# Graph attention on eight cores: mask slots, a row of scores, sums of x, the first conversion and the first norm change places

## The chip, the cores and the metric

The kernel runs on all 8 NeuronCores of one Trainium2 chip, each core with 512 of the 4096 nodes. No core waits for another. The metric is the device time in microseconds of the slowest core.

## What is computed

```python
ht  = (x @ W) by head                 # x 4096 x 128, 4 heads of 32
src = ht . a[:, :32];  tgt = ht . a[:, 32:]
e   = leaky_relu(src[:, None] + tgt[None, :], 0.01)
e   = where(adj > 0, e, -9e15)        # adj 4096 x 4096 int32
h   = softmax(e) @ ht
out = layernorm(x + h, eps=1e-5)
```

A leaky exponential is one of two products of exponentials, by the sign of src + tgt. So each head needs, for each pair of nodes, one comparison and the adjacency bit, and then matrix products of 0/1 masks with node values that are weighted by exp(tgt - max) or exp(0.01 (tgt - max)).

## The kernel before

Work is cut into 32 groups, each one head and four tiles of 128 neighbours (2048 mask columns on 128 partitions). Groups 0 to 15 take heads 0 and 1 in turn (even groups head 0), groups 16 to 23 head 2, groups 24 to 31 head 3. There is no scheduler: each engine runs the list that is written for it, and semaphores tie the lists.

- **SP** (SyncE) loads x in five pieces, then the eight chunks of adj, 1 MB each, into four slots; chunk k+4 waits until chunk k is converted.
- **PE** (TensorE) makes the row of scores of head 0 (`fill_srow`), then features and tgt of all 32 tiles in 11 fills of three tiles (L654) through three PSUM banks; fill p waits for the copy of fill p-3. Then come `s_place` (L661), the transpose of the maxima (L666), their broadcast (L668), the rows of scores of heads 1 to 3 (L632), 16 idle products that keep the engine in work (L636), and the groups (L680): 16 products with `edges` of 99 columns and 16 with `kmat` of 198. Ahead of group 3 stand the products of the sums of x (L727), one for each sum, with four rows in the trace for the two. Group 16 waits until both banks of head 0 are read (L474).
- **ACT** (ScalarE) copies the fills (L297), sums x over the nodes (L291, `sum_nodes`), takes the exponentials `et` (L305, L306) and then makes comparisons (`compare`, L277), 106 tiles, into mask slots `below`. Slots 0 to 7 are memory of their own; slots 8 to 15 lie on xT, 512 columns of x each, so slot 8 lies on the core's own rows `xoT`, which the rows of scores read.
- **DVE** (VectorE) compares the first tiles of head 0 itself (L381, `BY_VECTOR`, 22 tiles), takes the maximum of tgt (`tmax` L388, `tcol` L392, `tdiff` L396), converts adj to masks (`convert`, L352), splits the weighted values into bf16 parts (L419, L424, three steps a run), makes `kmat` (L368) and reads the sums. The first split waits for `et`. At the end it combines the last head and normalises in two halves.

Which piece of work stands beside which group is a table (`BESIDES`). The tail takes the halves in turn: statistics, moments (L595), the square root on ACT (L323), its inverse (L600), `norm` (L606). The first half of the output is stored by ACT's queue, the second by SP's, each after its norm.

Of the kernel before, what the change touches and what calls it, by code (L numbers as in the profile page):

```python
# [9 lines left out]
def graph_attention_residual_norm(  # L10
# [54 lines left out]
    place_of = {group: g for g, group in enumerate(GROUPS)}  # L65
    last_of = [place_of[h, G - 1] for h in range(H)]

    below_slot = [g // 2 + g % 2 * OWN_CSLOTS for g in range(CSLOTS)]


    run_tiles = [(h, n * 8, n * 8 + 8) for n in range(4) for h in range(2)]
# [16 lines left out]


    BY_VECTOR = tuple(place_of[0, n // GT] * GT + n % GT for n in range(22))  # L90
    BEFORE_TMAX, BEFORE_TCOL, BEFORE_TDIFF = 18, 20, 22

    ES_AT, MEAN_AT, MEAN_READ_AT = 6, 3, 9
    SUMS = ((0, 1024), (1024, 4096))
    SUM_AFTER = 3
    LAST_PIECES = ((0, 2), (2, 3), (3, 4))
    WARM, IDLE = 0, 16

# [15 lines left out]
    with ctx:  # L114
# [143 lines left out]
        def _(act):  # L258
            act.dma_start(wts[:, :], weights).then_inc(w_in, 16)

            def compare(k):
                g, i = k // GT, k % GT
                h, b = GROUPS[g]
                if k == first_own[h]:
                    if h:
                        act.wait_ge(srow_filled, h + 1)
                    else:
                        act.wait_ge(scores_copied, 1)
                if k == first_late:

                    act.wait_ge(proj_filled, FILLS)
                    act.wait_ge(srow_filled, H)
                    act.wait_ge(s_filled, 1)
                    act.wait_ge(x_summed, len(SUMS))
                if g >= CSLOTS and i == 0:
                    act.wait_ge(k_ready, g - CSLOTS + 1)
                nc.scalar.activation(below[g % CSLOTS][:, i * ROWS:(i + 1) * ROWS].bitcast(fp8),  # L277
                                     srow[h] if h else s_negative[:, :], ACT.Sign, bias=t[:, b * GT + i, h:h + 1],
                                     scale=1.0 if h else -1.0, saturate=False).then_inc(below_ready, 1)
# [5 lines left out]
            def sum_nodes(n):  # L285

                first, end = SUMS[n]
                for i in range(XCH):
                    if first <= X_CUTS[i] < end:
                        act.wait_ge(x_in[i], 16)  # L290
                nc.scalar.activation(unread[:, first:end], xT[:, first:end], ACT.Copy,  # L291
                                     accum_out=x_sums[:, n:n + 1]).then_inc(x_summed, 1)

            for p in range(FILLS):
                act.wait_ge(proj_filled, p + 1)
                first, end = fill_tiles(p)
                act.copy(features[:, first:end, :, 0:K].rearrange("p t h k -> p (t h) k"),  # L297
                         fills[p % RING][:, 0:(end - first) * WIDE].rearrange("p (c k) -> p c k", k=K)).then_inc(
                    proj_read, 1)
                if p == SUM_AFTER:  # L300
                    sum_nodes(0)
            act.wait_ge(proj_read, FILLS)
            sum_nodes(1)
            act.wait_ge(tdiff_ready, 1)
            nc.scalar.activation(et[:, :, :, 0], tdiff[:, :, :], ACT.Exp)  # L305
            nc.scalar.activation(et[:, :, :, 1], tdiff[:, :, :], ACT.Exp, scale=0.01).then_inc(et_ready, 1)  # L306
# [22 lines left out]
        def _(dve):  # L329
# [20 lines left out]
            def convert(k):  # L350
                dve.wait_ge(adj_in[k % ASLOTS], 16 * (k // ASLOTS + 1))
                nc.vector.tensor_scalar(edges[:, k, :].bitcast(fp8), adj_rows[:, k % ASLOTS, :], 0.0, EDGE,  # L352
                                        ALU.is_gt, ALU.mult, saturate=False).then_inc(adj_converted, 1)
# [22 lines left out]
            def compare(k):  # L376
                g, i = k // GT, k % GT
                tile = GROUPS[g][1] * GT + i
                dve.wait_ge(proj_read, tile // PER + 1)
                dve.wait_ge(scores_copied, 1)  # L380
                nc.vector.tensor_scalar(below[g][:, i * ROWS:(i + 1) * ROWS].bitcast(fp8),  # L381
                                        s_negative[:, :], t[:, tile, 0:1], 1.0, ALU.is_le, ALU.subtract,
                                        saturate=False).then_inc(below_by_vector, 1)
# [2 lines left out]
                compare(k)  # L386
            dve.wait_ge(proj_read, FILLS)
            nc.vector.tensor_reduce(tmax[:, :], t.rearrange("p t h -> p h t"), AX.X, ALU.max).then_inc(tmax_ready, 1)  # L388
            for k in BY_VECTOR[BEFORE_TMAX:BEFORE_TCOL]:
                compare(k)  # L390
            dve.wait_ge(tmax_filled, 1)
            nc.vector.tensor_reduce(tcol[:, :], tmax_place, AX.X, ALU.max).then_inc(tcol_ready, 1)  # L392
            for k in BY_VECTOR[BEFORE_TCOL:BEFORE_TDIFF]:
                compare(k)
            dve.wait_ge(tall_filled, 1)
            nc.vector.tensor_tensor(tdiff[:, :, :], t, tall_place.unsqueeze(1).broadcast_to([P, T, H]),  # L396
# [1 line left out]
            nc.vector.tensor_copy(tall[:, :], tall_place).then_inc(tall_copied, 1)  # L398
            for k in BY_VECTOR[BEFORE_TDIFF:]:
                compare(k)  # L400
            convert(0)
            dve.wait_ge(et_ready, 1)

            steps = [(*run, part) for run in run_tiles for part in range(PARTS)]
# [216 lines left out]
            invert_deviation(0)  # L621
            add_to_rows(1)
            take_stats(1)
            norm(0)
            take_moments(1)
            invert_deviation(1)
            norm(1)

# [1 line left out]
        def _(pe):  # L630
# [29 lines left out]
            for j in range(NT):  # L660
                last = nc.tensor.matmul(s_place[:, j * H:(j + 1) * H], xoT[:, j * P:(j + 1) * P], wsrc[:, :, 0],  # L661
                                        start=True, stop=True)
            last.then_inc(s_filled, 1)
            pe.wait_ge(consts_ready, 1)
            pe.wait_ge(tmax_ready, 1)
            nc.tensor.transpose(tmax_place, tmax[:, :], ident[:, :]).then_inc(tmax_filled, 1)  # L666
            pe.wait_ge(tcol_ready, 1)
            nc.tensor.matmul(tall_place, tcol[:, :].broadcast_to([H, P]), ident[0:H, 0:H],  # L668
                             start=True, stop=True).then_inc(tall_filled, 1)
            for h in range(1, H):  # L670
                fill_srow(h)

            pe.wait_ge(adj_converted, 1)
# [107 lines left out]
```

## Time and profile before

| | before |
|---|---|
| median of 3 runs | 101.52 us (101.09 to 101.84) |
| profiled execution, its own time | 101.58 us |
| span of its slowest core, core 2 | 99.8 us |
| spans of the eight cores | 98.2 to 99.8 us |
| PE busy on core 2 | 85.1 us |
| DVE, ACT busy | 86.8, 74.7 us |
| adj chunk, issue to landing | median 9.0 us |
| HBM read | 10.88 MB |
| granted clock, core 2, page line of 40 slices | 9 (full) in 39, 5 in the last |

All times of the trace count from the first instruction of the core. PE is the matmul stream, PEld its weight loads, which overlap. The profiled execution takes 1.8 us more than the span of its slowest core. In the 40 slices of the page (2.5 us each) slices 2 to 6 moved 288, 233, 287, 299 and 312 GB/s.

### The profile page before, as it was taken

To read this page: it belongs to the slowest core of one execution; us is meant where nothing else is said; L and a number is where in the kernel's file an instruction comes from. 1 tells how busy PE (TensorE), PEld (TensorE's weight loads), DVE (VectorE), ACT (ScalarE), POOL (GpSimd) and SP (SyncE) were. 2 spreads that over 40 slices of the span, in tenths; PEclk is the share of its full clock that TensorE was granted. 3 is DMA by queue.
4 is the path that set the end of the run, shared out by engine and by line. 5 is a ranking of instruction groups with operands and counts; after the bars stand their busy time and mean duration, and the time that the engine had idled before them with its cause. 6 is when DMAs were issued, how large, how long until landed. Compare 5 with 4: busy or idle time off the path is not lost.

```text
span 99.8 us, 2725 instructions; the slowest of 8 cores (98.2 to 99.8 us)
## 1 busy us (share of the span) xinstructions
PE 85.1 (85%) x1129; PEld 81.2 (81%) x1129; DVE 86.8 (87%) x175; ACT 74.7 (75%) x130; POOL 1.8 (2%) x13
## 2 busy tenths in 40 slices
PE   0089999698899999999999998999999999999100
PEld 0058999547799999999999997999999999999000
DVE  0032999799999999999999999999999999998971
ACT  5001387958999999999999999999999999600110
POOL 6000000000000000000000000000000000000000
PEclk9999999999999999999999999999999999999995
DMA  2999999998809785840000000000000000000003
GB/s 13 288 233 287 299 312 355 328 361 177 351 3 312 154 338 95 309 170 1 7 0 0 0 7 0 0 7 0 0 0 7 0 3 7 0 0 7 0 0 105
DMA packets 2460, 11.32 MB, mean 113 GB/s; under 512 B 272, under 2 KB 656, under 8 KB 1424
## 3 DMA queue, kind: packets, MB, share of 16 engines
q1 hardware_dynamic: 2160, 10.88, 35.1%
q10 hardware_dynamic: 288, 0.26, 0.8%
q8 instruction: 9, 0.15, 0.6%
q14 instruction: 3, 0.02, 0.1%
HBM read 10.88 MB, written 0.26 MB: 112 GB/s over the span
## 4 chain that ended last, share of the span: by engine, by line
PE 76%; DVE 13%; DMA 4%; issue 2%; ACT 1%; DVEq 0%
PE acc L680 64%; PE acc L654 9%; DMA wts<-weights 4%; DVE own_parts L424 3%; PE acc L632 2%; DVE own_parts L419 1%; DVE own_below L381 1%; DVE joined L474 1%; DVE y L606 1%; DVE y L582 1%; ACT features L297 1%; DVE edges L352 1%; DVE kmat L368 1%; PE small L642 1%; DVE joined L562 1%
## 5 line engine op out<-in xcount | busy, mean ns | idle before, releaser
L277 ACT ACTIVATE xT<-srows,features 128x512 fp8e4<-128x512 f32 x64 | 43.0, 1000 | 1.5 <-PE srows L632 1.5
L680 PE MATMUL acc<-own_parts,kmat 128*128 128x198 bf16 (+1 forms) x384 | 35.9, 244 | 0.0
L680 PEld LDWEIGHTS acc<-own_parts,kmat 128*128 128x128 fp8e4 x384 | 31.6, 96 | 0.0
L277 ACT ACTIVATE own_below<-srows,features 128x512 fp8e4<-128x512 f32 x32 | 23.1, 1167 | 0.0
L680 PE MATMUL acc<-own_parts,edges 128*128 128x99 bf16 x320 | 17.9, 207 | 0.8 <-DVE own_parts L424 0.8
L680 PEld LDWEIGHTS acc<-own_parts,edges 128*128 128x128 fp8e4 x320 | 16.4, 96 | 1.2 <-DVE own_parts L424 1.2
L424 DVE TENSOR_TENSOR own_parts<-own_parts 128x528 f32<-128x528 f32 (+1 forms) x20 | 16.3, 815 | 0.3
L680 PE MATMUL acc<-adj_rows,kmat 128*128 128x198 bf16 x128 | 12.8, 251 | 0.0
L297 ACT COPY features<-acc 128x396 f32<-128x396 f32 (+1 forms) x11 | 5.0, 482 | 9.6 <-PE acc L654 9.6
L680 PEld LDWEIGHTS acc<-adj_rows,kmat 128*128 128x128 fp8e4 x128 | 11.2, 97 | 0.0
L368 DVE SCALAR_TENSOR_TENSOR kmat<-xT,edges 128x512 uint32<-128x512 uint32 (+2 forms) x18 | 11.2, 623 | 0.0
L368 DVE SCALAR_TENSOR_TENSOR kmat<-own_below,edges 128x512 uint32<-128x512 uint32 x16 | 11.0, 685 | 0.0
L654 PEld LDWEIGHTS acc<-wx,xT 128*128 128x128 f32 x64 | 9.7, 237 | 1.2 <-issue 1.0
L381 DVE TENSOR_SCALAR own_below<-s_negative,features 128x512 fp8e4<-128x512 f32 x22 | 9.1, 480 | 1.2 <-ACT features L297 1.1
L352 DVE TENSOR_SCALAR edges<-adj_rows 128x2048 fp8e4<-128x2048 int32 x8 | 9.7, 1218 | 0.0
L654 PE MATMUL acc<-wx,xT 128*128 128x132 f32 x64 | 9.7, 324 | 0.0
L419 DVE TENSOR_TENSOR own_parts<-features,et 128x528 f32<-128x528 f32 (+1 forms) x10 | 8.1, 812 | 0.0
L323 ACT ACTIVATE rstd<-moments,eps 128x2 f32<-128x2 f32 x2 | 0.6, 296 | 9.7 <-DVE moments L595 9.7
L680 PE MATMUL acc<-adj_rows,edges 128*128 128x99 bf16 x128 | 7.2, 207 | 0.5 <-issue 0.5
L680 PEld LDWEIGHTS acc<-adj_rows,edges 128*128 128x128 fp8e4 x128 | 6.6, 96 | 0.7 <-issue 0.7
L277 ACT ACTIVATE own_below<-s_negative,features 128x512 fp8e4<-128x512 f32 x10 | 7.0, 911 | 0.0
L424 DVE TENSOR_TENSOR adj_rows<-adj_rows 128x528 f32<-128x528 f32 x8 | 5.6, 704 | 0.1
(72 smaller groups left out, 56.2 us busy)
## 6 DMA issues: line engine op xcount, KB each, us to landing
adj_rows<-adj_t SPq DMA_DIRECT2D x8, 1024.0 KB, 9.0
xT<-x_t SPq DMA_DIRECT2D x3, 512.0 KB, 8.3
xT<-x_t SPq DMA_DIRECT2D x2, 256.0 KB, 4.4
y<-x_own SPq DMA_DIRECT2D x1, 256.0 KB, 8.4
wts<-weights ACTq DMA_DIRECT2D x1, 129.0 KB, 3.9
out<-y ACTq DMA_DIRECT2D x1, 128.0 KB, 1.7
out<-y SPq DMA_DIRECT2D x1, 128.0 KB, 1.7
```

Of the source, the lines that this page charges most:

```text
L277: nc.scalar.activation(below[g % CSLOTS][:, i * ROWS:(i + 1) * ROWS].bitcast(fp8), srow[h] if h else s_negative[:, :], ACT.Sign, bias=t[:, ...
L297: act.copy(features[:, first:end, :, 0:K].rearrange("p t h k -> p (t h) k"), fills[p % RING][:, 0:(end - first) * WIDE].rearrange("p (c k) ...
L352: nc.vector.tensor_scalar(edges[:, k, :].bitcast(fp8), adj_rows[:, k % ASLOTS, :], 0.0, EDGE, ALU.is_gt, ALU.mult, saturate=False).then_in ...
L368: nc.vector.scalar_tensor_tensor(kmat[:, g % KSLOTS, cols].bitcast(u32), below[g % CSLOTS][:, cols].bitcast(u32), BELOW_SHIFT, edges[:, GR ...
L381: nc.vector.tensor_scalar(below[g][:, i * ROWS:(i + 1) * ROWS].bitcast(fp8), s_negative[:, :], t[:, tile, 0:1], 1.0, ALU.is_le, ALU.subtra ...
L419: ins = nc.vector.tensor_tensor(sides[:, :, :, 0, :], features[:, tiles, h, 1:S].unsqueeze(2).broadcast_to([P, end - first, 2, K]), et[:, ...
L424: ins = nc.vector.tensor_tensor(sides[:, :, :, part, :], sides[:, :, :, part - 1, :], upper[:, :, :, part - 1, :, 1], ALU.subtract)
L474: return nc.vector.tensor_reduce(joined[:, h, i * JB:(i + 1) * JB, :, :], view, AX.X, ALU.add)
L562: link_bank(i, nc.vector.tensor_tensor(joined[:, H - 1, rows[i]], joined[:, H - 1, rows[i]], es[:, H - 1, rows[i]].unsqueeze(3).broadcast_ ...
L632: nc.tensor.matmul(srow[h], wsrc[:, h, :], xoT[:, :], start=True, stop=True).then_inc(srow_filled, 1)
L654: last = nc.tensor.matmul(fills[p % RING][:, (z - first) * WIDE:(z - first + 1) * WIDE], xT[:, z * P:(z + 1) * P], wx[:, :, :].rearrange(" ...
L680: return nc.tensor.matmul(sums(h, j)[:, of], masks[:, cols].bitcast(fp8), parts16[h % VSLOTS][:, b * GT + i, 1::2][:, of], start=b == 0 an ...
```

## The change

Six edits, all of order or of size of a piece:

1. Slots of groups with an odd number (of the first 16) are turned by one: group 1 takes slot 9 and group 15 slot 8. The wait for all rows of scores and for `s_place` moves from the first comparison on xT to the one that takes slot 8.
2. PE makes the row of scores of head 1 ahead of the transpose of the maxima.
3. ACT makes one comparison of group 1 (`EARLY`) between the last sum of x and the exponentials.
4. x is summed in four pieces (512, 512, 1024, 2048 columns), the first three after fills 0, 1 and 5; before it was 1024 after fill 3 and 3072 at the end. PE has four products of sums in place of two.
5. DVE compares 20 tiles in place of 22, and ACT the two others. The first chunk of adj is converted right behind `tmax`; it stood behind `tdiff`.
6. In the tail the moments of the second half are taken ahead of the norm of the first.

```diff
@@ -65,7 +65,7 @@
     place_of = {group: g for g, group in enumerate(GROUPS)}
     last_of = [place_of[h, G - 1] for h in range(H)]
 
-    below_slot = [g // 2 + g % 2 * OWN_CSLOTS for g in range(CSLOTS)]
+    below_slot = [g // 2 if g % 2 == 0 else OWN_CSLOTS + (g // 2 + 1) % (CSLOTS - OWN_CSLOTS) for g in range(CSLOTS)]
 
 
     run_tiles = [(h, n * 8, n * 8 + 8) for n in range(4) for h in range(2)]
@@ -87,12 +87,14 @@
                24: "si", 25: "sq", 26: "sy", 27: "rr", 28: "m", 29: "da", 30: "i"}
 
 
-    BY_VECTOR = tuple(place_of[0, n // GT] * GT + n % GT for n in range(22))
-    BEFORE_TMAX, BEFORE_TCOL, BEFORE_TDIFF = 18, 20, 22
+    BY_VECTOR = tuple(place_of[0, n // GT] * GT + n % GT for n in range(20))
+    BEFORE_TMAX, BEFORE_TDIFF = 18, 19
+
+    EARLY = 1
 
     ES_AT, MEAN_AT, MEAN_READ_AT = 6, 3, 9
-    SUMS = ((0, 1024), (1024, 4096))
-    SUM_AFTER = 3
+    SUMS = ((0, 512), (512, 1024), (1024, 2048), (2048, 4096))
+    SUM_AFTER = (0, 1, 5)
     LAST_PIECES = ((0, 2), (2, 3), (3, 4))
     WARM, IDLE = 0, 16
 
@@ -269,9 +271,10 @@
                 if k == first_late:
 
                     act.wait_ge(proj_filled, FILLS)
+                    act.wait_ge(x_summed, len(SUMS))
+                if below_slot[g % CSLOTS] == OWN_CSLOTS and i == 0 and g < CSLOTS:
                     act.wait_ge(srow_filled, H)
                     act.wait_ge(s_filled, 1)
-                    act.wait_ge(x_summed, len(SUMS))
                 if g >= CSLOTS and i == 0:
                     act.wait_ge(k_ready, g - CSLOTS + 1)
                 nc.scalar.activation(below[g % CSLOTS][:, i * ROWS:(i + 1) * ROWS].bitcast(fp8),
@@ -297,10 +300,12 @@
                 act.copy(features[:, first:end, :, 0:K].rearrange("p t h k -> p (t h) k"),
                          fills[p % RING][:, 0:(end - first) * WIDE].rearrange("p (c k) -> p c k", k=K)).then_inc(
                     proj_read, 1)
-                if p == SUM_AFTER:
-                    sum_nodes(0)
+                if p in SUM_AFTER:
+                    sum_nodes(SUM_AFTER.index(p))
             act.wait_ge(proj_read, FILLS)
-            sum_nodes(1)
+            sum_nodes(len(SUM_AFTER))
+            for _ in range(EARLY):
+                compare(own_tiles.pop(0))
             act.wait_ge(tdiff_ready, 1)
             nc.scalar.activation(et[:, :, :, 0], tdiff[:, :, :], ACT.Exp)
             nc.scalar.activation(et[:, :, :, 1], tdiff[:, :, :], ACT.Exp, scale=0.01).then_inc(et_ready, 1)
@@ -386,11 +391,10 @@
                 compare(k)
             dve.wait_ge(proj_read, FILLS)
             nc.vector.tensor_reduce(tmax[:, :], t.rearrange("p t h -> p h t"), AX.X, ALU.max).then_inc(tmax_ready, 1)
-            for k in BY_VECTOR[BEFORE_TMAX:BEFORE_TCOL]:
-                compare(k)
+            convert(0)
             dve.wait_ge(tmax_filled, 1)
             nc.vector.tensor_reduce(tcol[:, :], tmax_place, AX.X, ALU.max).then_inc(tcol_ready, 1)
-            for k in BY_VECTOR[BEFORE_TCOL:BEFORE_TDIFF]:
+            for k in BY_VECTOR[BEFORE_TMAX:BEFORE_TDIFF]:
                 compare(k)
             dve.wait_ge(tall_filled, 1)
             nc.vector.tensor_tensor(tdiff[:, :, :], t, tall_place.unsqueeze(1).broadcast_to([P, T, H]),
@@ -398,7 +402,6 @@
             nc.vector.tensor_copy(tall[:, :], tall_place).then_inc(tall_copied, 1)
             for k in BY_VECTOR[BEFORE_TDIFF:]:
                 compare(k)
-            convert(0)
             dve.wait_ge(et_ready, 1)
 
             steps = [(*run, part) for run in run_tiles for part in range(PARTS)]
@@ -621,8 +624,8 @@
             invert_deviation(0)
             add_to_rows(1)
             take_stats(1)
+            take_moments(1)
             norm(0)
-            take_moments(1)
             invert_deviation(1)
             norm(1)
 
@@ -661,13 +664,14 @@
                 last = nc.tensor.matmul(s_place[:, j * H:(j + 1) * H], xoT[:, j * P:(j + 1) * P], wsrc[:, :, 0],
                                         start=True, stop=True)
             last.then_inc(s_filled, 1)
+            fill_srow(1)
             pe.wait_ge(consts_ready, 1)
             pe.wait_ge(tmax_ready, 1)
             nc.tensor.transpose(tmax_place, tmax[:, :], ident[:, :]).then_inc(tmax_filled, 1)
             pe.wait_ge(tcol_ready, 1)
             nc.tensor.matmul(tall_place, tcol[:, :].broadcast_to([H, P]), ident[0:H, 0:H],
                              start=True, stop=True).then_inc(tall_filled, 1)
-            for h in range(1, H):
+            for h in range(2, H):
                 fill_srow(h)
 
             pe.wait_ge(adj_converted, 1)
```

PE between the last fill and the groups, before (`srows` are the rows of scores of heads 1 to 3):

```order
L661 MATMUL small<-wsrc,xT 128x4 x3
L666 MATMUL small<-ident,tmax 4x128 [waits tmax_ready,consts_ready]
L668 MATMUL small<-ident,tcol 128x4 [waits tcol_ready]
L632 MATMUL srows<-xT,wsrc 128x512 x3
L636 MATMUL acc<-ones 128x128 [waits adj_converted]
```

and in the change:

```order
L664 MATMUL small<-wsrc,xT 128x4 x3
L635 MATMUL srows<-xT,wsrc 128x512
L670 MATMUL small<-ident,tmax 4x128 [waits tmax_ready,consts_ready]
L672 MATMUL small<-ident,tcol 128x4 [waits tcol_ready]
L635 MATMUL srows<-xT,wsrc 128x512 x2
L639 MATMUL acc<-ones 128x128 [waits adj_converted]
```

One of the three rows of scores moved ahead of the transpose.

DVE from the maximum to the first split, before:

```order
L388 TENSOR_REDUCE tmax<-features 128x4 [waits proj_read]
L381 TENSOR_SCALAR own_below<-s_negative,features 128x512 [waits scores_copied,proj_read] x2
L392 TENSOR_REDUCE tcol<-small 4x1 [waits tmax_filled]
L381 TENSOR_SCALAR own_below<-s_negative,features 128x512 [waits scores_copied,proj_read] x2
L396 TENSOR_TENSOR tdiff<-features,small 128x128 [waits tall_filled]
L398 COPY tall<-small 128x4
L352 TENSOR_SCALAR edges<-adj_rows 128x2048 [waits adj_in0]
L419 TENSOR_TENSOR own_parts<-features,et 128x16x33 [waits consts_ready,et_ready]
```

and in the change:

```order
L393 TENSOR_REDUCE tmax<-features 128x4 [waits proj_read]
L357 TENSOR_SCALAR edges<-adj_rows 128x2048 [waits adj_in0]
L396 TENSOR_REDUCE tcol<-small 4x1 [waits tmax_filled]
L386 TENSOR_SCALAR own_below<-s_negative,features 128x512 [waits scores_copied,proj_read]
L400 TENSOR_TENSOR tdiff<-features,small 128x128 [waits tall_filled]
L402 COPY tall<-small 128x4
L386 TENSOR_SCALAR own_below<-s_negative,features 128x512 [waits scores_copied,proj_read]
L422 TENSOR_TENSOR own_parts<-features,et 128x16x33 [waits consts_ready,et_ready]
```

The conversion moved between `tmax` and `tcol`, and two of the four comparisons are gone.

DVE at the end of the tail, before:

```order
L589 BN_STATS stats<-y 128x6 [waits dve_chain]
L589 BN_STATS stats<-y 128x6
L606 TENSOR_SCALAR y<-y,moments,rstd 128x128 [waits dve_chain,moments_ready]
L606 TENSOR_SCALAR y<-y,moments,rstd 128x128
L595 BN_AGGR moments<-stats 128x2 [waits dve_chain]
L595 BN_AGGR moments<-stats 128x2
L600 RECIPROCAL rstd<-rstd 128x2 [waits deviation_ready]
```

and in the change:

```order
L592 BN_STATS stats<-y 128x6 [waits dve_chain]
L592 BN_STATS stats<-y 128x6
L598 BN_AGGR moments<-stats 128x2 [waits dve_chain]
L598 BN_AGGR moments<-stats 128x2
L609 TENSOR_SCALAR y<-y,moments,rstd 128x128 [waits dve_chain,moments_ready]
L609 TENSOR_SCALAR y<-y,moments,rstd 128x128
L603 RECIPROCAL rstd<-rstd 128x2 [waits deviation_ready]
```

The two moments moved ahead of the two norms.

## Rows read from the trace of the kernel before

**Rows 1.** The cores: span and mean granted clock of TensorE.

```profile
core 6: 99.2 us, clock 0.960
```

**Rows 2.** Chain that ended last, core 2: start us, us, what.

```profile
26.66 4.58 PE acc L680 x64
31.23 0.47 PE small L727 x4
31.70 28.30 PE acc L680 x416
60.00 0.47 issue
60.47 30.70 PE acc L680 x480
```

**Rows 3.** Timeline before group 16, core 2: start us, us, engine.

```profile
59.33 1.04 DVE L474 TENSOR_REDUCE joined<-acc 128x132 f32<-128x396 f32 x2
...
60.44 0.78 PEld L680 LDWEIGHTS acc<-adj_rows,edges 128*128 128x128 fp8e4 x16 [0.68 <-issue]
```

**Rows 4.** Core 2: stretch, its us, PE, PEld, DVE, ACT, POOL busy, PEclk, DMA.

```profile
31.20:45.00 13.80, 13.80 (x206) 13.79 (x205) 13.70 (x20) 13.80 (x25) 0.00 (x0) 1.00 0.70 230
```

**Rows 5.** Timeline from the fills to the first split, core 2.

```profile
14.91 2.55 PEld L654 LDWEIGHTS acc<-wx,xT 128*128 128x128 f32 x22 [0.18 <-ACT features L297]
...
17.50 0.95 PE L661 MATMUL small<-wsrc,xT 128*128 128x4 f32 x8
...
18.11 0.38 DVE L388 TENSOR_REDUCE tmax<-features 128x4 f32<-128x128 f32 x1 [0.62 <-ACT features L297]
18.41 0.88 DVE L381 TENSOR_SCALAR own_below<-s_negative,features 128x512 fp8e4<-128x512 f32 x2
...
18.64 0.27 PE L666 MATMUL small<-ident,tmax 128*4 128x128 f32 x1 [0.19 <-DVE tmax L388]
19.19 0.27 DVE L392 TENSOR_REDUCE tcol<-small 4x1 f32<-4x128 f32 x1
...
19.52 0.38 PE L668 MATMUL small<-ident,tcol 4*128 4x4 f32 x2 [0.61 <-DVE tcol L392]
...
19.83 2.84 PE L632 MATMUL srows<-xT,wsrc 128*128 128x512 f32 x6
20.18 0.38 DVE L396 TENSOR_TENSOR tdiff<-features,small 128x128 f32<-128x128 f32 x1
...
20.56 1.20 DVE L352 TENSOR_SCALAR edges<-adj_rows 128x2048 fp8e4<-128x2048 int32 x1
...
21.07 0.31 ACT L306 ACTIVATE et<-tdiff 128x128 f32<-128x128 f32 x1
...
21.69 0.69 DVE L419 TENSOR_TENSOR own_parts<-features,et 128x528 f32<-128x528 f32 x1
```

**Rows 6.** Line of the sums, core 2: ns min/median/max, starts.

```profile
L291 ACT ACTIVATE unread<-xT x2: 1062/1914/2767, 13.3 to 18.1; 128x1024 bf16<-128x1024 f32 x1, 128x3072 bf16<-128x3072 f32 x1
```

**Rows 7.** Timeline of the tail, core 2.

```profile
95.41 0.29 DVE L589 BATCH_NORM_STATS2 stats<-y 128x6 f32<-128x32 f32 x2
95.61 0.59 DVE L606 TENSOR_SCALAR y<-y,moments,rstd 128x128 f32<-128x128 f32 x2
96.11 0.28 DVE L595 BATCH_NORM_AGGREGATE moments<-stats 128x2 f32<-128x12 f32 x2
96.42 0.30 ACT L323 ACTIVATE rstd<-moments,eps 128x2 f32<-128x2 f32 x1 [1.76 <-DVE moments L595]
...
97.02 0.60 DVE L606 TENSOR_SCALAR y<-y,moments,rstd 128x128 f32<-128x128 f32 x2
```

**Rows 8.** Timeline of core 6, the three rows of scores.

```profile
18.71 4.54 PE L632 MATMUL srows<-xT,wsrc 128*128 128x512 f32 x6
```

**Rows 9.** Core 6 by stretch, columns as in Rows 4.

```profile
16.10:19.50 3.40, 2.20 (x14) 1.61 (x13) 3.40 (x12) 3.35 (x5) 0.00 (x0) 1.00 1.04 328
19.60:22.90 3.30, 3.30 (x5) 1.14 (x4) 3.30 (x8) 0.40 (x2) 0.00 (x0) 0.50 1.03 325
```

## The prediction

> **What bounds the kernel now.** Read the cores first. Core 2 sets the span with 99.8 us; core 6 comes next at 99.2, with the lowest mean granted clock [rows 1]. The sum below is made on core 2, against the profiled execution's own 101.58 us, which stands 0.06 us over the median of 101.52.
>
> Then the chain of waits of core 2 [rows 2]. From 26.66 us to the tail it is almost all PE: 416 products take 28.30 us, which is 13 groups of 32 at 2.18 us, and 480 more take 30.70 us. There are two things between them. Ahead of group 3 stand 0.47 us of products of sums. Ahead of group 16 PE stands idle for 0.47 us. The timeline shows who is waited for there: DVE reads the two banks of head 0 from 59.33 us on for 1.04 us, and PE's next weight load starts at 60.44, right behind it [rows 3]. DVE has next to no gap from its first split at 21.69 us up to that place: 13.70 busy of 13.80 us in the stretch from 31.2 to 45.0 [rows 4]. So PE has no work to lose: whatever starts DVE's first split earlier by some amount moves group 1 and group 16 by the same amount, and with them the end. The time is decided in three places: the way to the first split, the idle place ahead of group 16, and the tail.
>
> Last, the timeline from the last fill to the first split [rows 5]. On DVE nothing waits from tmax at 18.11 to the split at 21.69. That is 3.58 us: tmax 0.30 (to the next start), two comparisons 0.78, tcol 0.20, two comparisons 0.79, tdiff and the copy of tall 0.38, the conversion 1.13. The exponentials end at 21.38, 0.31 us ahead of the split, so DVE's own work is late there, and the chain tmax, PE, tcol, PE, tdiff, ACT has slack.
>
> **Part 1: DVE's work around the maximum.** Two comparisons leave, 0.79 us. Without waits the split would start at 20.90. The chain through PE and ACT now decides, so I follow it. It begins at tmax as before, 18.11 to 18.49. PE ends the products of L661 at 18.45 and then makes one row of scores: six records in 2.84 us, start to start 0.89 us for a row's two records (19.83 to the idle products at 22.50, a third of it). So the transpose starts not at 18.64 but at about 18.37 + 0.89 = 19.26, and ends 0.27 later at 19.53. DVE's conversion starts where the comparisons did, at 18.41, and leaves DVE free at 19.54. The two meet: tcol starts at 19.60 where it started at 19.19. From tcol to the second product is 0.33 (19.19 to 19.52), so 19.93, then 0.38 to 20.31, and tdiff starts at 20.36 and ends at 20.74; it was 20.18 to 20.56. The comparisons beside it, 0.39 each, fit into its waits.
>
> The exponentials then start at 20.78. The two took 0.51 us from the start of the first (0.31 before the end, and 0.20 between the starts: they end at 21.38 [rows 5]). So they end at 21.30, and the split starts at 21.36. The gain is 21.69 - 21.36 = 0.33 us. The bounds: 0.79 if the chain never were late, and 0 if the row of scores ahead of the transpose and the hand-overs take 0.33 us more than above. I take 0.33, since each of its pieces has a row.
>
> The conversion needs adj's first chunk at 18.41. It comes fourth in size behind 2.1 MB of x in one queue: at the 233 to 312 GB/s of the page's slices 3.2 MB are in by about 14 us, an estimate. Its cover is over 4 us. SP's load of the fifth chunk, which waits for this conversion, also leaves 2 us earlier; nobody waits for it before the three chunks ahead of it are converted.
>
> **Part 2: ACT.** The sum of 1024 columns took 1062 ns and that of 3072 took 2767 [rows 6], so 0.833 ns a column, and 2048 columns take 1.91 us. The last sum starts at 18.11 as before and lets the next piece start at 20.02, not at 20.87. In the gap of 0.76 us before tdiff is there, ACT makes its early comparison (0.68 us alone, 0.57 from start to start), and its row of scores is ready by 19.53. It ends about 20.75, so `et` is hardly held; 0 to 0.1 us. The other three sums cost 0.2 us more each in fixed time. The first two lie in waits of ACT for fills. The third, 1.05 us with its read, stands after fill 5 in place of fill 3's. Before, it held PE's fill 7 by 0.18 us [rows 5]. Now fill 7 is free and fill 9 waits for the copy of fill 6, which ends at about 16.25, where fill 9 started before (14.91 + 1.35 = 16.26). So the last copy ends where it did; I take 0, between -0.18 and +0.2.
>
> ACT gets two more comparisons, 1.2 us, but starts its long run at about 21.2 instead of 22.8 with one made. It stays as far ahead of DVE. The slots cost nothing: the wait for all rows of scores stands now at group 15.
>
> **Part 3: PE's products of sums.** Two more products, 0.47 us [rows 2]. They lie in the chain from group 3 on, but PE idles 0.47 to 0.68 us ahead of group 16 (its own idle time and that of its weight loads [rows 2, 3]), and DVE does not wait for PE there. PE reaches group 16 at 60.00 - 0.33 + 0.47 = 60.14, and DVE releases it at 60.44 - 0.33 = 60.11. So the products cost 0, at most 0.03. If that cover is gone they cost 0.47.
>
> **Part 4: the tail.** Statistics end at 95.70. Before, the two norms came next (95.61), then the moments (96.11), then ACT's root 96.42 to 96.72, and the last norm at 97.02 [rows 7]. Now the moments can start at 95.73, end at 96.01, and the root runs 96.04 to 96.34 beside the norms, which take DVE from 95.92 to 96.42. The inverse follows there at once and the last norm at 96.69: 0.33 us earlier. The first half's store leaves 0.3 us later (norm ends 96.51, not 96.20) but still before the second's. Bounds: with moments, both norms and the 0.30 from the root's end to the norm all in a row, 0.28 + 0.59 + 0.30 = 1.17 us behind the statistics instead of 1.32, the gain is 0.15; with the norms wholly beside the root, 0.28 + 0.30 + 0.30 + 0.06, it is 0.38.
>
> **Sum.** 101.58 - 0.33 - 0.33 + 0 = 100.92 us.
>
> **The rivals.**
>
> *A: the start gains nothing.* The transpose waits behind a row of scores, and the chain through tcol and tall is now as late as DVE's own work was. What speaks for it: the slack was only 0.31 us and the row takes 0.6 of it. Against: the conversion fills the same time. It needs 0.33 us more than the rows say. Then 101.58 - 0.33 = 101.25.
>
> *B: the sums' products show.* The idle place ahead of group 16 covers them only if DVE is as late as now. If DVE gains more than PE (or another wait of PE goes), 0.47 is paid: 100.92 + 0.47 = 101.4.
>
> *C: slower, by TensorE's clock.* On core 6 (core 3 was alike) the granted clock was 0.50, the 1.2 GHz level, from 19.6 to 22.9 us, after a stretch (16.1 to 19.5) in which PE was busy 2.20 of 3.40 us [rows 9]. The six records of the rows of scores took 4.54 us there [rows 8] instead of 2.84: 1.70 us. The change moves a row of scores out of the stretch ahead of group 0, so PE, which stood 0.39 us there, stands about 0.6. If the clock of core 2 falls over the first groups, 1.70 us are lost on PE and only 0.2 of them are hidden ahead of group 16 (0.68 - 0.47): 100.92 + 1.50 = 102.4. It decides from the point at which the fall begins after 22 us and not before. Against it: the page's clock line of core 2 stands at 9 in all slices but the last, the stand of 0.39 us included. The Trainium skill, "TensorE: Matmul & The Clock Gate", section "HAM oscillation — how this bites in real kernels", has waits between short bursts of products send TensorE back to half rate, so that each next burst starts cold; by that rule it would be this rival's time, and the trace agrees only for the stretch before 19.6 us, which the change fills.
>
> *D: faster, by the same clock.* The row that moves ahead fills just the stretch after which core 6 fell, 0.89 us more work in it. If in usual executions the slowest core is one that fell, its loss goes too. Core 6 stood 0.6 us below core 2 with its fall [rows 1]; with that again, 100.92 - 0.6 = 100.3.
>
> **How the numbers follow.** The forecast (100.6 to 101.2) gets 0.60, A 0.16, B 0.08, C 0.06, D 0.10. The predicted time is 100.9. The range of 100.3 to 101.5 leaves out C and the lower half of D. One per cent is 1.02 us, about what a measurement of this kernel can tell from no change. Faster by more takes less than 100.5: most of D and a little of the forecast, 0.14. Slower by more takes over 102.5, the upper half of C, 0.04. Within it 0.82.
>
> **What would show it.** In the changed trace of the slowest core: first split 3.2 to 3.3 us after tmax starts (3.58 before); transpose 1.1 to 1.2 us after tmax's start (0.53 before); no DVE wait between conversion and tcol over 0.1 us; the exponentials right behind tdiff; the idle place ahead of group 16 under 0.1 us on PE; eight rows of L731 in about 0.94 us; last norm 1.3 us after the last statistics (1.6 before); no half clock at 19.6 us on early cores. I am wrong if copies of the fills end later relative to the first fill, if group 16 starts later relative to the split than 38.8 us, or if a core shows the lower clock after 22 us.

## The result and the profile after

| | before | after |
|---|---|---|
| median of 10 executions | 101.24 us | 100.49 us |
| lowest to highest | 100.93 to 101.84 | 99.81 to 100.85 |
| profiled execution, own time | 101.58 us | 100.51 us |
| span of its slowest core | 99.8 us (core 2) | 98.8 us (core 5) |

The ratio is 0.9927 with an interval of 0.9905 to 0.9950: 0.75 us less, with 0.5 to 1.0 inside the interval. The prediction had 0.66 less, from 101.58 to 100.92. Its starting point, one execution, lies 0.34 above the median of ten, and that is most of the distance between 100.92 and the measured 100.49.

In some executions the cores of a die, or of both, show a lower granted clock (about 0.82) and the time is near 109 us; every time, ratio and count in this document, of the experiments too, is of the executions without it.

The cores of the profiled execution after, as in [rows 1]:

```profile
core 2: 97.2 us, clock 0.982
...
core 5: 98.8 us, clock 0.990
```

Between the two slowest cores lie 1.0 us, more than between the medians. For 0.35 of it tmax simply starts earlier, 17.76 against 18.11 us. Among the eight cores of the profile before, this start lay anywhere from 16.4 to 18.1 us, so two single cores are no measure of the change up to there. What moves it, beside the start of the fills, is when TensorE's clock rises, which is seen in the trace as the point at which the pace of the fills doubles: 12.26 us on core 2 before, 11.52 on core 5 after. Where it comes late, tmax starts 0.03 us behind the last copy; where it comes early, DVE's comparisons are the last to end ahead of tmax. These are the late and the early cores below. The fills themselves did not get slower: on core 5 after, the pace doubles 3.58 us behind the first fill and tmax starts 9.82 behind it, and on core 7 of e1_tail_only, whose start is that of the kernel before, the two are 3.60 and 9.82. From tmax on, the cores of one kernel whose clock held agree within 0.1 us, and there the comparison is made.

The timeline of core 5 around the maximum, after (start us, us, engine), which answers to [rows 5]:

```profile
15.91 1.20 PEld L657 LDWEIGHTS acc<-wx,xT 128*128 128x128 f32 x10 [0.18 <-ACT features L300]
...
17.76 1.91 ACT L294 ACTIVATE unread<-xT 128x2048 bf16<-128x2048 f32 x1
17.76 0.38 DVE L393 TENSOR_REDUCE tmax<-features 128x4 f32<-128x128 f32 x1 [0.38 <-ACT features L300]
...
18.06 1.22 DVE L357 TENSOR_SCALAR edges<-adj_rows 128x2048 fp8e4<-128x2048 int32 x1
...
18.90 0.27 PE L670 MATMUL small<-ident,tmax 128*4 128x128 f32 x1
19.21 0.28 DVE L396 TENSOR_REDUCE tcol<-small 4x1 f32<-4x128 f32 x1
...
19.54 0.38 PE L672 MATMUL small<-ident,tcol 4*128 4x4 f32 x2 [0.37 <-DVE tcol L396]
...
19.88 0.69 ACT L280 ACTIVATE xT<-srows,features 128x512 fp8e4<-128x512 f32 x1
19.96 0.40 DVE L400 TENSOR_TENSOR tdiff<-features,small 128x128 f32<-128x128 f32 x1
...
20.46 0.31 ACT L310 ACTIVATE et<-tdiff 128x128 f32<-128x128 f32 x1
...
21.01 0.71 DVE L422 TENSOR_TENSOR own_parts<-features,et 128x528 f32<-128x528 f32 x1 [0.19 <-ACT et L311]
```

Count from tmax, 17.76. The transpose starts 1.14 later (0.53 before), held by the row of scores. But tcol starts at 1.45, right when the conversion leaves DVE free, tdiff at 2.20, the exponentials at 2.70 and the first split at 3.25, where it was 3.58. The split now waits 0.19 us for the exponentials: DVE's own work is no longer last. ACT's early comparison starts at 19.88, 0.11 us behind the end of the accumulator's read that follows the last sum, and holds the exponentials to 20.46, 0.10 behind the end of tdiff. PE's stall by a copy is still 0.18 us (15.91), only two fills later than before.

The chain that ended last, core 5 after, in order of time, which answers to [rows 2]:

```profile
26.00 4.58 PE acc L684 x64
30.58 0.91 PE small L731 x8
31.49 28.30 PE acc L684 x416
59.79 0.03 issue
59.81 30.70 PE acc L684 x480
```

The products of sums (now eight rows in the trace in place of four) went from 0.47 to 0.91 us, and the idle time ahead of group 16 went from 0.47 to 0.03. The timeline there, after, as in [rows 3]:

```profile
58.67 1.04 DVE L477 TENSOR_REDUCE joined<-acc 128x132 f32<-128x396 f32 x2
...
59.78 0.77 PEld L684 LDWEIGHTS acc<-adj_rows,edges 128*128 128x128 fp8e4 x16 [0.24 <-issue]
```

From the first split to group 16 it is 38.80 us, before 38.78. PE's added work is gone in its idle time, and the stretches of 28.30 and 30.70 us are the same to 0.01.

The tail of core 5 after, as in [rows 7]:

```profile
94.75 0.29 DVE L592 BATCH_NORM_STATS2 stats<-y 128x6 f32<-128x32 f32 x2
95.08 0.28 DVE L598 BATCH_NORM_AGGREGATE moments<-stats 128x2 f32<-128x12 f32 x2
95.27 0.55 DVE L609 TENSOR_SCALAR y<-y,moments,rstd 128x128 f32<-128x128 f32 x2
95.39 0.30 ACT L328 ACTIVATE rstd<-moments,eps 128x2 f32<-128x2 f32 x1 [1.38 <-DVE moments L598]
...
96.01 0.60 DVE L609 TENSOR_SCALAR y<-y,moments,rstd 128x128 f32<-128x128 f32 x2
```

From the start of the last statistics to the last norm it is 1.26 us, before 1.61. ACT's root (95.39 to 95.69) runs beside the norms.

So the profile gives 0.33 at the first split and 0.35 in the tail on core 5, together 0.68, of the 0.75 between the medians. Over the cores the way from tmax to the split is 3.15 to 3.25, so up to 0.42 where the clock rose early.

### The profile page after: what moved, and what is told of

Same layout as the page of the kernel before. It is cut to its first block, busy times and chain, and to the rows that moved or that the text cites. A ratio compares the mean times of both kernels' runs of the same rounds, so it can differ in the third digit from the quotient of the medians.

```text
span 98.8 us, 2732 instructions; the slowest of 8 cores (97.2 to 98.8 us)
## 1 busy us (share of the span) xinstructions
PE 85.1 (86%) x1133; PEld 81.1 (82%) x1133; DVE 86.1 (87%) x173; ACT 76.3 (77%) x136; POOL 1.8 (2%) x13
## 4 chain that ended last, share of the span: by engine, by line
PE 77%; DVE 10%; ACT 4%; DMA 4%; issue 2%; DVEq 0%; ACTq 0%
PE acc L684 64%; PE acc L657 9%; DMA wts<-weights 4%; DVE own_parts L427 3%; PE acc L635 2%; ACT unread L294 2%; DVE joined L477 1%; PE small L731 1%; DVE y L585 1%; ACT features L300 1%; DVE y L609 1%; ACT xT L280 1%; DVE own_parts L422 1%; DVE kmat L373 1%; PE small L645 1%
## 5 line engine op out<-in xcount | busy, mean ns | idle before, releaser
L684 PEld LDWEIGHTS acc<-own_parts,edges 128*128 128x128 fp8e4 x320 | 16.4, 96 | 1.3 <-DVE own_parts L427 1.3
L386 DVE TENSOR_SCALAR own_below<-s_negative,features 128x512 fp8e4<-128x512 f32 x20 | 8.2, 481 | 1.2 <-ACT features L300 1.1
L280 ACT ACTIVATE own_below<-s_negative,features 128x512 fp8e4<-128x512 f32 x12 | 8.2, 892 | 0.0
```

The source lines that it names most:

```text
L684: return nc.tensor.matmul(sums(h, j)[:, of], masks[:, cols].bitcast(fp8), parts16[h % VSLOTS][:, b * GT + i, 1::2][:, of], start=b == 0 an ...
```

## The experiments

All were compared with the kernel before on the same chip, e1 to e4 on one and e5 to e10 on another. A clock that fell is one that stood at 0.50 for a while around the rows of scores. "Split" is the start of the first split counted from tmax.

| | split, us | split to group 16 | statistics to norm | ratio to before (interval) |
|---|---|---|---|---|
| before | 3.57 to 3.58 | 38.78 | 1.61 | 1 |
| the change | 3.15 to 3.25 | 38.80 | 1.26 | 0.9927 (0.9905 to 0.9950) |
| e1_tail_only | 3.57 to 3.59 | 38.77 | 1.25 | 0.9979 (0.9951 to 1.0007) |
| e2_products_twice_before | 3.58 | 38.77 | 1.61 | 0.9996 (0.9979 to 1.0014) |
| e3_products_twice_after | 3.25 | 39.51 | 1.26 | none |
| e4_row_behind | 3.14 to 3.16 | 38.79 | 1.25 | 0.9947 (0.9921 to 0.9972) |
| e5_convert_behind | 4.11 | 38.79 | 1.25 | 1.0040 (1.0025 to 1.0055) |
| e6_no_early | 3.15 to 3.18 | 38.81 | 1.26 | 0.9940 (0.9918 to 0.9963) |
| e7_convert_ahead | 2.55 to 2.57 | 38.80 | 1.25 | 0.9876 (0.9860 to 0.9892) |
| e8_ahead_and_kept_busy | 2.66 to 2.68 | 38.80 | 1.25 | 0.9909 (0.9887 to 0.9931) |
| e9_two_sums | 4.10 | 38.80 | 1.25 | 1.0013 (0.9987 to 1.0039) |
| e10_two_sums_no_early | 3.31 | 38.80 | 1.25 | 0.9923 (0.9896 to 0.9949) |

The columns of durations are of cores whose clock held; for e5, e9 and e10 the split is that of late cores (the earliest have 3.8, 3.6 and 3.15). Only two executions of e4 count, and one of e3, 101.46 us, so e3 has no ratio; the rows of e3 are from core 0 of another execution, whose own clock held.

**e1_tail_only: the tail alone.**

```diff
+            take_moments(1)
             norm(0)
-            take_moments(1)
```

> The kernel before with the tail edit alone: the moments of the second half ahead of the norm of the first. My theory (part 4 of the prediction): last norm 1.26 us after the last statistics start, 1.61 before; 0.35 us less, so a ratio of about 0.9965. First split 3.58 us after tmax, as before. Rival: the end is set by the first half's store, which now leaves later; then the last norm moves and the time does not.

Measured: 1.25 us on all eight cores instead of 1.61, so the norm is 0.36 us earlier, and the spans end with it. The time alone can't settle it: 0.9979 fits 0.9965 and, at the edge of its interval, 1. The rival is against the trace: on core 7 the last norm starts at 96.10 and the span ends at 98.9, 2.8 us behind, as in the kernel before (97.02 and 99.8). The first half's store leaves later and the end does not, so it does not set the end.

**e2_products_twice_before: PE's added products in the kernel before.**

```diff
-                    for n in range(len(SUMS)):
+                    for _ in range(2):
+                        for n in range(len(SUMS)):
...
```

(`...` marks lines left out, here the same product, indented.)

> The kernel before with the two products of the sums of x made twice over (same values), which is PE's extra work of the change and nothing else. Theory (part 3): PE idles 0.47 to 0.68 us ahead of group 16, which covers the 0.47: group 16 starts 38.8 us after the first split as before, idle there about 0, ratio 1.000. Rival B: not covered, group 16 starts at 39.25, ratio 1.005.

Core 2, timeline at the products and at group 16:

```profile
30.79 1.07 PE L728 MATMUL small<-wts,x_sums 128*128 128x128 f32 x8
```

```profile
59.03 1.04 DVE L474 TENSOR_REDUCE joined<-acc 128x132 f32<-128x396 f32 x2
...
60.14 0.77 PEld L680 LDWEIGHTS acc<-adj_rows,edges 128*128 128x128 fp8e4 x16 [0.22 <-issue]
```

The eight records took 1.07 us where the four took 0.63, and group 16 still starts 38.77 us after the split. PE's weight loads waited 0.22 us there; it was 0.68 in the same place of the kernel before. The cover is real, and rival B's 0.47 is not paid.

**e3_products_twice_after: the same once more, in the change.** The edit is the same.

> The changed kernel with its four products of sums made twice over: eight more records, 0.91 us. Theory (part 3): the cover is used up (0.03 us of idle left, 0.24 on the weight loads), so nearly all shows: group 16 starts 39.5 to 39.7 us after the first split, ratio to the change 1.007 to 1.009, about 101.3 us. Rival: PE's work there never counts, since DVE sets the pace: 38.8 and 100.5.

```profile
30.58 1.97 PE L732 MATMUL small<-wts,x_sums 128*128 128x128 f32 x16
```

```profile
60.69 0.80 PE L684 MATMUL acc<-adj_rows,edges 128*128 128x99 bf16 x14
```

Core 0 (first split at 21.18): group 16 starts 39.51 us after it, 0.71 later than in the change, and no idle time stands in the row. Eight more records cost 0.91, of which 0.20 is still hidden, about the 0.24 of idle weight loads. So the products of sums are free here while that idle time lasts, and at full price from there. The time, 101.46 in one execution, is near the 101.3 expected.

**e4_row_behind: the row of scores behind the maximum again.**

```diff
-    EARLY = 1
+    EARLY = 0
-            fill_srow(1)
             pe.wait_ge(consts_ready, 1)
...
-            for h in range(2, H):
+            for h in range(1, H):
                 fill_srow(h)
```

> The changed kernel with the row of scores of head 1 made behind the maximum again, and so without ACT's early comparison. Theory: DVE's conversion decides tcol, not the transpose; the transpose starts 0.53 us after tmax instead of 1.14, but tcol only 0.05 to 0.3 earlier, and the first split 3.15 to 3.2 us after tmax against 3.15 to 3.25. The time is the same on cores whose clock holds. Theory on the clock: on cores whose clock rises early (9.2 to 9.4 us), it falls again at about 19.5, as on cores 3 and 6 of before, since PE's work leaves that stretch. Rival A: the row ahead of the transpose is what limits, and the split comes 0.3 us or more earlier than in the change.

Core 0, timeline around the maximum (tmax at 17.00), then busy time by stretch:

```profile
17.52 0.27 PE L669 MATMUL small<-ident,tmax 128*4 128x128 f32 x1 [0.29 <-DVE tmax L393]
18.42 0.27 DVE L396 TENSOR_REDUCE tcol<-small 4x1 f32<-4x128 f32 x1
...
19.05 0.30 PEld L635 LDWEIGHTS srows<-xT,wsrc 128*128 128x128 f32 x2
```

```profile
16.80:20.10 3.30, 2.05 (x10) 1.28 (x10) 3.14 (x8) 2.57 (x5) 0.00 (x0) 1.00 1.02 328
20.20:23.50 3.30, 3.30 (x6) 1.05 (x6) 3.30 (x8) 3.28 (x6) 0.00 (x0) 0.50 1.03 348
```

The transpose starts 0.52 after tmax instead of 1.14, and tcol 1.42 instead of 1.45. So the row ahead of the transpose costs 0.03 us, and rival A, which needs 0.33, is out. What it buys is in the second fence. On this core the clock, up since about 10 us, fell to 0.50 after a stretch in which PE was busy 2.05 of 3.30 us, and the rows of scores took 4.44 us. From the split to the last statistics this core needs 74.84 us, the unfallen cores 73.72: 1.1 us. In the two executions that count (100.54 and 100.80 us) a fallen core was the slowest, in one of them level with an unfallen one. I had put no price on a fall in the expectation.

Counted over all executions (a core whose mean granted clock is under 0.97): before 123 of 376 cores fell. In 6 of the 47 executions a fallen core alone was the slowest, in 4 more it was level with an unfallen one. In the change 0 of 80 fell, in e4 5 of 16.

**e5_convert_behind: the conversion behind tdiff again.**

```diff
-            convert(0)
             dve.wait_ge(tmax_filled, 1)
...
             for k in BY_VECTOR[BEFORE_TDIFF:]:
                 compare(k)
+            convert(0)
```

> The changed kernel with one thing undone: DVE converts adj's first chunk behind tdiff and the comparisons again. Theory: DVE's 1.13 us of conversion now stand on the path. tcol waits for the transpose (1.45 us after tmax, as now), tdiff at 2.20 as now, then 0.38, a comparison 0.39 and 1.13, so the first split comes 4.1 us after tmax instead of 3.25; with ratio to the kernel before about 1.002 (0.5 lost at the start, 0.35 won in the tail). Rival: the conversion's place is free, since the chain through PE and ACT decides; 3.25 and the time of the change.

Core 7, tmax at 17.82:

```profile
19.26 0.28 DVE L395 TENSOR_REDUCE tcol<-small 4x1 f32<-4x128 f32 x1 [1.06 <-PE small L670]
...
20.79 1.22 DVE L357 TENSOR_SCALAR edges<-adj_rows 128x2048 fp8e4<-128x2048 int32 x1
...
21.92 0.70 DVE L422 TENSOR_TENSOR own_parts<-features,et 128x528 f32<-128x528 f32 x1
```

DVE stands 1.06 us for the transpose, which the conversion filled in the change, and converts later on the path. Split 4.10, 0.85 more than in the change. Without the move of the conversion the rest of the change costs 0.5 us at the start, so the start's gain needs it. It needs the other half of edit 5 too, by the rows and not by a run: before, DVE worked without a wait from tmax to the split [rows 5], so turning its pieces round with all four comparisons kept would gain nothing. That was not tried.

This run also shows the transpose by itself: with no conversion ahead of it, tcol still starts 1.44 us after tmax.

**e6_no_early: no early comparison.** Edit: `EARLY = 0`.

> The changed kernel without ACT's early comparison, all else kept. Theory: the early comparison holds the exponentials by 0.06 to 0.10 us on cores whose clock rose late (2.70 us after tmax, where tdiff would allow 2.63) and not on early ones, so the first split comes 3.15 us after tmax on all cores, 0.1 earlier on the slowest; the time is 0 to 0.1 us less, under what can be measured. PE's row ahead of the transpose stays, so no core's clock falls at 19 us. Rival: ACT's long run of comparisons gets late without it and DVE waits for masks, 0.3 us or more.

Measured: 3.18 on the cores that had 3.25, and nothing to be told in the time. The early comparison costs 0.07 us on late cores, and nothing is lost without it: no mask came late, and no clock fell (0 of 80).

**e7_convert_ahead: the conversion ahead of tmax.**

```diff
-    BY_VECTOR = tuple(place_of[0, n // GT] * GT + n % GT for n in range(20))
-    BEFORE_TMAX, BEFORE_TDIFF = 18, 19
-
-    EARLY = 1
+    BY_VECTOR = tuple(place_of[0, n // GT] * GT + n % GT for n in range(19))
+    BEFORE_TMAX, BEFORE_TCOL, BEFORE_TDIFF = 16, 17, 18
+
+    EARLY = 0
...
-    WARM, IDLE = 0, 16
+    WARM, IDLE = 0, 6
...
+            convert(0)
             dve.wait_ge(proj_read, FILLS)
...
-            convert(0)
+            for k in BY_VECTOR[BEFORE_TMAX:BEFORE_TCOL]:
+                compare(k)
...
-            fill_srow(1)
```

The row of scores of head 1 is behind the maximum again, as in e4. DVE makes one comparison less, two of the 18 ahead of tmax move behind it, and PE makes 6 idle products in place of 16.

> A version that follows from the reading: adj's first chunk is converted ahead of tmax, where DVE of a late core waits 0.4 to 0.6 us for the last fill; 16 comparisons stand ahead of it, 3 behind, ACT makes one more and none early; the row of scores of head 1 is behind the maximum again, and 6 idle products instead of 16. Theory: tcol 1.1 us after tmax, tdiff 1.65, first split 2.65 against 3.25, and the end 0.5 us earlier on cores whose clock holds, about 100.0 us. But TensorE's clock falls at 18 to 20 us on cores whose clock rose early, which costs them 1.1 us, so they may set the time, about 100.5. Rival: DVE's way to tmax gets longer by the same 0.33 us (one conversion for two comparisons), and nothing is won: tmax to split 2.65, but tmax later.

Core 6:

```profile
16.32 1.22 DVE L357 TENSOR_SCALAR edges<-adj_rows 128x2048 fp8e4<-128x2048 int32 x1
...
17.65 0.38 DVE L394 TENSOR_REDUCE tmax<-features 128x4 f32<-128x128 f32 x1
...
18.49 0.28 DVE L398 TENSOR_REDUCE tcol<-small 4x1 f32<-4x128 f32 x1
...
19.24 0.39 DVE L402 TENSOR_TENSOR tdiff<-features,small 128x128 f32<-128x128 f32 x1
...
20.22 0.71 DVE L424 TENSOR_TENSOR own_parts<-features,et 128x528 f32<-128x528 f32 x1
```

Split 2.57, 0.68 less than in the change and 0.59 less than in e4, which is the nearer kernel: the rest is the early comparison and the row. tmax does not move on late cores: it starts 0.03 us behind the last copy, and the conversion lies in DVE's wait for it. On early cores the rival came in part: tmax starts 9.56 us behind the first fill, where it was 9.22, so 0.34 of the gain is given back there. The median is 99.76 us. Ratio 0.9876, and the interval ends below the change's. 9 of 32 cores fell, and in 2 of 4 executions one of them was the slowest, at 98.0 us of span, where unfallen cores of the same executions have up to 97.9. (15 more cores show a mean clock of 0.976 to 0.978. In the profiled execution theirs fell only at about 93 us, when PE had nothing left to do, and they lost nothing.) From the split to the last statistics a fallen core needs 74.27 us: 0.55 over the others, half of the price in e4. With 6 idle products at half rate instead of 16 that fits, but it was not tried by itself.

**e8_ahead_and_kept_busy: idle products for the clock.**

```diff
+            pe.wait_ge(scores_copied, 1)
+            for _ in range(10):
+                nc.tensor.matmul(acc[:, RING, 0:P], ones[:, :], ones[:, :], start=True, stop=True)
             pe.wait_ge(tcol_ready, 1)
```

The edit is made to e7, behind the transpose.

> The version before with ten idle products between the transpose and the product of the maxima, in PE's wait of 0.6 us there, onto a bank that nobody reads. Theory: the clock does not fall on any core (in the change it never did, with the row of scores in that place), all else as in the version before, so about 100.0 us. Rival: idle products of 128 columns do not hold the clock, and early cores fall as in the version with the row behind the maximum.

This theory fell. 9 of 48 cores fell, as the rival had it, and the ten products held the broadcast of the maxima: tdiff 0.87 after tcol, not 0.75, and the split at 2.67. The idle products cost 0.1 us at the start, and they do not prevent a fall. Whether they make it rarer can't be told from 9 of 48 against 9 of 32.

**e9_two_sums and e10_two_sums_no_early: x summed in two.**

```diff
-    SUMS = ((0, 512), (512, 1024), (1024, 2048), (2048, 4096))
-    SUM_AFTER = (0, 1, 5)
+    SUMS = ((0, 1024), (1024, 4096))
+    SUM_AFTER = (3,)
```

and in e10 `EARLY = 0` too.

> The changed kernel with x summed in two pieces as before (1024 columns after fill 3, 3072 at the end), all else kept. Theory: the last sum ends 2.7 us after tmax, the early comparison stands behind it, so the exponentials start at 3.4 instead of 2.70 and the first split at 3.9 against 3.25: 0.65 us lost at the start; PE has two products less, which only widens its idle place ahead of group 16 to 0.5 us. Ratio to the kernel before about 0.9995, to the change 1.0065. Rival: the four sums are worth nothing, since DVE and the chain through PE decide: 3.25.

> The same without the early comparison. Theory: the exponentials start when the sum of 3072 columns ends, 2.76 us after tmax, against 2.70 in the change; the first split at 3.3. So the four sums are what makes room for the early comparison, and without it they are worth only 0.1 us at the start. Rival: the split comes at 3.9 here too, the sum being later for another reason.

e9, core 3 (tmax at 17.39), then e10, core 5 (tmax at 16.85):

```profile
20.36 0.69 ACT L280 ACTIVATE xT<-srows,features 128x512 fp8e4<-128x512 f32 x1
...
20.95 0.31 ACT L310 ACTIVATE et<-tdiff 128x128 f32<-128x128 f32 x1
...
21.49 0.71 DVE L422 TENSOR_TENSOR own_parts<-features,et 128x528 f32<-128x528 f32 x1 [1.03 <-ACT et L311]
```

```profile
19.62 0.30 ACT L310 ACTIVATE et<-tdiff 128x128 f32<-128x128 f32 x1
...
20.16 0.71 DVE L422 TENSOR_TENSOR own_parts<-features,et 128x528 f32<-128x528 f32 x1 [0.25 <-ACT et L311]
```

In e9 the exponentials start at 3.56 and the split at 4.10, 0.2 later than I expected: the early comparison started not at the end of the sum but 0.1 us behind its read, and took 0.59 more. In e10 the split is at 3.31, 0.06 over the change. So the four sums make room for the early comparison and do little else for the start: e10's time is the change's. And as the early comparison gains nothing either (e6), edits 3 and 4 together bought no time that these runs can tell. What carries the gain is edit 5 (0.33 us on the slowest core) and edit 6 (0.35). One thing I had not foreseen: with the row ahead of the transpose in place, 15 of 80 cores of e9 and 8 of 48 of e10 fell. The row alone does not hold the clock (e10), and neither do the four sums alone (e4); with both, 0 of 192 cores fell (the change, e5 and e6).

## Why the prediction held, and where it missed

*The start (part 1).* Forecast: transpose 1.15 after tmax, tcol 1.49, tdiff 2.25, exponentials 2.67, split 3.25. Measured on the slowest core: 1.14, 1.45, 2.20, 2.70, 3.25. The steps are off by up to 0.05, the sum not. That tcol is decided by transpose and conversion together holds: the conversion alone brings it at 1.42 (e4), the transpose alone at 1.44 (e5), both at 1.45.

*ACT (part 2).* The hold of 0 to 0.1 us was 0.07 to 0.10 (e6), in spite of one step that was off by more: the early comparison was to start 1.91 us after the last sum's start and started 2.12 after, as it waits for the sum's result, the accumulator's read included, where the exponentials before started at the end of the sum itself. tdiff came late enough to hide most of that; in e9 it showed as the 0.2 us. The stall of the fills moved and kept its 0.18, as computed, and tmax comes as long after the first fill as before (9.82 us on the pair of cores above). The turned slots left no wait on ACT from the exponentials to the last comparison; they were not tried alone.

*PE's products (part 3).* 0.44 more us, 0.02 paid (38.80 against 38.78). e2 and e3 show the cover from both sides. Its size is nearer to the idle time of the weight loads (0.68) than to that of the products (0.47): 0.44 went into it with the change and 0.20 more with e3.

*The tail (part 4).* 0.35 to 0.36 instead of 0.33. Of the sum this is the term that was too small, by 0.03. The rest of the 0.09 between 0.66 and 0.75 is less than the interval of the measurement. That 0.66 and 0.75 agree so well is in part luck, as that interval is from 0.5 to 1.0.

*The rivals.* A is out by e4, B by e2. C did not come: no clock of the change fell in the groups. D's mechanism is real, since a third of the cores fell before and none after, but its price is not what I gave it. It assumed that fallen cores set the time. In 37 of 47 executions before they did not. In the traces they are early cores, and even with their loss of 0.3 to 0.55 us most end ahead of the late ones. My reason for the change being safe from the clock, the work of the row in that stretch, was half of it, as e9 and e10 show. In my account of C, the fall of core 6 was priced by the six records alone, 1.70 us; what reached group 16 was 0.55 on that core and 0.30 on core 3 (39.33 and 39.08 against 38.78), and 1.12 in e4.

What stays open is what in PE's work decides a fall. e6 and e10 differ in nothing but the sums, 0 of 80 against 8 of 48 fell, and none of the eight cores of e10's profile is one that fell, so no trace shows the difference. PE's busy time in the stretch does not tell them apart, as the last section shows.

## What to carry to other kernels

Ask of each engine on the way to a first result what it does while it waits, and put the long independent piece there: the conversion was worth 0.85 us behind tmax compared with behind tdiff, and ahead of tmax another 0.6 on late cores, with the comparisons moved to suit. Work added to the busiest engine was free here up to the next place at which it waits for another, and the waiting time there was its budget. With eight cores the slowest sets the time, so an edit that helps only the fast ones shows in the trace and not in the metric.

## What the runs showed of the hardware

- TensorE's granted clock fell from 1.00 to 0.50, its 1.2 GHz level, without any long idle time of PE: in the stretch of 3.3 to 3.4 us before, PE was busy 2.20 us on core 6 before, 2.05 on core 0 of e4 and 2.63 on core 0 of e9, and its longest single wait was under 1 us. Busy time alone does not decide it: core 7 before was busy 2.45 us in the same stretch as core 6, less than that core of e9, and its clock held. Core 2 of the change was busy 2.73 and held too. The rows are core 7 before, then core 2 of the change, with the columns of [rows 4]:

```profile
16.10:19.50 3.40, 2.45 (x12) 1.44 (x12) 3.40 (x10) 3.36 (x5) 0.00 (x0) 1.00 0.98 320
19.60:22.90 3.30, 2.92 (x35) 1.94 (x34) 3.30 (x9) 1.81 (x4) 0.00 (x0) 1.00 0.96 318
```

```profile
15.20:18.60 3.40, 2.73 (x17) 1.86 (x17) 3.33 (x8) 3.25 (x5) 0.00 (x0) 1.00 0.99 340
18.70:22.00 3.30, 2.81 (x26) 1.63 (x25) 3.18 (x10) 3.18 (x8) 0.00 (x0) 1.00 1.01 348
```

- Ten idle bf16 products of 128 columns in a gap did not prevent it (9 of 48 cores fell, 9 of 32 without them).
- In such a fall the three rows of scores took 4.24 to 4.54 us instead of about 2.8. From the first split to the last statistics it cost 0.3 and 0.55 us on the two fallen cores before, 0.55 in e1, e2, e7 and e8, 1.1 in e4, and nothing on the three fallen cores of e9 (73.72 to 73.74), where the split waits for ACT until later. So the same half rate cost from 0 to 1.1 us here, by what waited on PE behind it.
